# Index stage of a graph network pipelined over graphs, with the count loads moved into the attention stage

**Profiler page.** One profiled execution on the slowest core, in us unless ns is written; L12 is line 12 of the kernel. 1 busy time (PEld: TensorE's weight loads), 2 busy tenths in 40 slices (PEclk: granted clock), 3 DMA queues, 4 the chain that ended last, 5 costly groups with the idle time before them and its releaser, 6 DMA issues. The chain is left out here.

```text
span 5467.4 us, 50922 instructions
## 1 busy us (share of the span) xinstructions
PE 2483.5 (45%) x16403; PEld 1552.4 (28%) x16403; DVE 4018.2 (73%) x7742; ACT 1508.5 (28%) x2347; POOL 1616.7 (30%) x1533
## 2 busy tenths in 40 slices
PE   1111158876776876776776776776400000000005
PEld 0101126543443444444444444444300000000003
DVE  6776626588689689689689689689682799998752
ACT  1333316443343343343343343343300000000000
POOL 0111100034034034034034034034267830288331
PEclk5555559787787787787777787777755555555555
DMA  2323111021021021021021021021012640011000
GB/s 59 92 92 92 54 23 30 10 47 27 6 46 27 9 45 24 11 41 29 12 41 27 18 41 28 16 37 26 13 21 46 56 26 0 8 22 21 10 10 21
DMA packets 232002, 173.01 MB, mean 32 GB/s; under 512 B 179060, under 2 KB 179124, under 8 KB 231348
## 3 DMA queue, kind: packets, MB, share of 16 engines
q0 software_dynamic: 51072, 63.94, 7.5%
q1 hardware_dynamic: 82848, 95.21, 6.3%
q10 hardware_dynamic: 97812, 10.56, 2.4%
HBM read 139.46 MB, written 30.13 MB: 31 GB/s over the span
## 5 line engine op out<-in xcount | busy, mean ns | idle before, releaser
L779 POOL DMA_INDIRECT slots<-graph_table,n_index x798 | 787.8, 987 | 2375.6 <-DMA feature_table<-k_h 1256.0
L829 PE MATMUL ps_att<-kT,qT 64*128 64x512 f32 x2048 | 761.7, 881 | 786.0 <-DVE neg_max L1053 764.9
L904 ACT ACTIVATE prob<-neg,neg_max 128x1024 f32<-128x1024 f32 x512 | 588.4, 1149 | 1124.2 <-DVE neg_max L1053 1122.1
L1053 DVE CUSTOM_DVE_ANT_0 neg<-ps_att,bias_t 128x1024 f32<-128x1024 f32 x512 | 606.1, 1221 | 256.6 <-PE ps_att L829 233.8
L1646 PE MATMUL ps_mlp<-k_ident,mix 128*64 128x128 f32 x64 | 15.3, 420 | 1440.9 <-ACT mix L1666 1440.9
L910 ACT COPY probT<-ps_att 128x1024 f32<-128x1024 f32 x512 | 515.0, 1006 | 560.1 <-PE ps_att L840 559.3
L840 PE MATMUL ps_att<-k_ident,prob 128*128 128x128 f32 x4096 | 633.5, 304 | 56.0 <-ACT probT L910 56.0
L840 PEld LDWEIGHTS ps_att<-k_ident,prob 128*128 128x128 f32 x4096 | 505.5, 156 | 393.8 <-issue 363.4
L829 PEld LDWEIGHTS ps_att<-kT,qT 64*128 64x128 f32 x2048 | 244.0, 256 | 1056.5 <-DVE neg_max L1053 814.7
L852 PE MATMUL ps_att<-probT,vals 128*64 128x128 f32 x8192 | 517.9, 280 | 8.8 <-ACT probT L910 8.8
L1427 POOL DMA_INDIRECT gvals<-feature_table,n_index x309 | 390.5, 1264 | 402.8 <-DVEq L1509 308.9
(11 more groups left out here) (210 smaller groups left out, 4675.7 us busy)
## 6 DMA issues: line engine op xcount, KB each, us to landing
iadj<-in_adj SPq DMA_DIRECT2D x64, 512.0 KB, 4.2
adj_t<-in_adj SPq DMA_DIRECT2D x64, 512.0 KB, 3.7
row<-ranked_rows SPq DMA_DIRECT2D x56, 256.0 KB, 2.7
slots<-graph_table,n_index POOLq DMA_INDIRECT x798
gvals<-feature_table,n_index POOLq DMA_INDIRECT x309, 2.7
top_row<-ranked_rows SPq DMA_DIRECT2D x88, 32.0 KB
gstage<-feature_table,n_index POOLq DMA_INDIRECT x151, 2.7
k_x<-in_x SPq DMA_DIRECT2D x8, 256.0 KB, 6.1
```

The source lines that it names most:

```text
L779: nc.gpsimd.indirect_dma_start(out=slots[n % 2][:, s * S.C:(s + 1) * S.C], out_offset=None, in_=d["graph_table"][b], in_offset=bass.Indire ...
L829: last = nc.tensor.matmul(bank(2 * e + half), qT[r:r + S.D, hp, i * P:(i + 1) * P], kT[r:r + S.D, hp, half * BANK:(half + 1) * BANK], star ...
L904: nc.scalar.activation(prob[e][:], neg[e][:], ACT.Exp, scale=-1.0, bias=neg_max[u][:, h:h + 1], accum_out=row_sum[u][:, h:h + 1]).then_inc ...
L1053: nc.vector.tensor_tensor_reduce(out=neg[e][:], in0=bank(2 * e, 2), in1=bias_t[u][:], scale=-1.0, scalar=3.0e38, op0=ALU.add, op1=ALU.min, ...
```

**Timings so far.**

- time, median of 3 runs: 5467.49 us (5465.41 to 5469.45)
- profiled execution: time / span: 5469.23 / 5467.4 us
- busy: VectorE: 4018.2 us (73%)
- busy: TensorE matmul: 2483.5 us (45%)
- busy: ScalarE: 1508.5 us (28%)
- busy: GpSimd: 1616.7 us (30%)
- index stage: first adjacency load to the last count-derived operation: 63.5 to 735 us of the span

**Computes.**

```python
neigh = (adj_ > 0) & ~eye
rank = cumsum(neigh, -1) - neigh;  nb = neigh.sum(-1)
skip = max(where(nb > 10, (nb + 1) // 2, 1), 1)
rem  = neigh & (skip > 1) & (rank % skip == skip - 1) & mask
rem  = rem | swapaxes(rem, 1, 2)
nd   = where(rem, 0, adj_) > 0           # kept neighbours, and the node itself
s    = sort(where(nd, x, inf), axis=2);  nv = nd.sum(2)
for tau, w in zip((0.25, 0.5, 0.75), (0.25, 0.5, 0.25)):
    pos = tau * max(nv - 1, 0)           # quantile position among nv values
    agg = agg + w * interpolate(s, pos)
```

**Patch.**

- VectorE's program is cut into `rank_neighbours`, `find_removed` and `place_rows`. Graph b+1 is ranked between the removed edges of graph b and its thinned rows; the positions of graph b-1 are made after the removed edges of graph b.
- ScalarE centres graph b+1 between the counting and the sign passes of graph b.
- `order`, `worth`, `centre`, `radius`, `ahead` and `below` have two buffers. The values that ScalarE writes only for their sums go to `order` and `worth`.
- `worth` is computed ahead of the small operations on the degrees.
- The 96 loads of the counts, and the operations that make `n_at` of them (`find_positions`), move into the attention stage: the loads behind its first loads, the operations behind the listing of the first two row tiles of graph 0. ScalarE waits for `at_made` before it uses `n_at`.

```diff
-        order = buf("iorder", [P, S.T, S.N], FP16)
-        worth = buf("iworth", [P, S.T, S.N], FP16)
+        order = [buf(f"iorder{w}", [P, S.T, S.N], FP16) for w in range(2)]
+        worth = [buf(f"iworth{w}", [P, S.T, S.N], FP16) for w in range(2)]
...
@@ index stage, scalar
+            def centres(b):
                 for k in range(S.T):
                     n = b * S.T + k
                     act.wait_ge(order_masked, n + 1)
                     after(act, rem_made, n - 1)
-                    nc.scalar.activation(cent[k % 2][:], order[:, k, :], ACT.Abs, bias=centre[:, k:k + 1]).then_inc(centred, 1)
+                    nc.scalar.activation(cent[k % 2][:], order[b % 2][:, k, :], ACT.Abs, bias=centre[b % 2][:, k:k + 1])\
+                        .then_inc(centred, 1)
+
+            centres(0)
+            for b in range(S.B):
                 for k in range(S.T):
                     act.wait_ge(thinned, b * S.T + k + 1)
-                    last = nc.scalar.activation(keep[:, k, :], thin[b % 2][:, k, 0:S.N], ACT.Sign,
+                    last = nc.scalar.activation(order[b % 2][:, k, :], thin[b % 2][:, k, 0:S.N], ACT.Sign,
                                                 accum_out=degs[:, b * S.T + k:b * S.T + k + 1])
                 last.then_inc(counted, 1)
+                if b + 1 < S.B:
+                    centres(b + 1)
                 act.wait_ge(key_turned, b + 1)
                 for k in range(S.T):
-                    last = nc.scalar.activation(order[:, k, :], bank(KB, 2), ACT.Sign, bias=below[:, k:k + 1],
-                                                accum_out=ahead[:, k:k + 1])
+                    last = nc.scalar.activation(worth[b % 2][:, k, :], bank(KB, 2), ACT.Sign, bias=below[b % 2][:, k:k + 1],
+                                                accum_out=ahead[b % 2][:, k:k + 1])
                 last.then_inc(placed, 1)
...
@@ index stage, vector
+            def find_removed(b):
                 after(v, both_done, b * S.T)
                 for k in range(S.T):
                     v.wait_ge(centred, b * S.T + k + 1)
-                    nc.vector.tensor_scalar(rem[:, k, :], cent[k % 2][:], radius[:, k:k + 1], None, ALU.is_equal)\
+                    nc.vector.tensor_scalar(rem[:, k, :], cent[k % 2][:], radius[b % 2][:, k:k + 1], None, ALU.is_equal)\
                         .then_inc(rem_made, 1)
+
+            def place_rows(b):
+                v.wait_ge(placed, b + 1)
+                nc.vector.tensor_scalar(places[:, graph(b)], ahead[b % 2][:], 0.5, 0.5 * (S.N - 1), ALU.mult, ALU.add)
+                v.drain()
+                nc.vector.tensor_copy(sb["place"][:, graph(b)], places[:, graph(b)])
+                v.drain().then_inc(place_made, 1)
+
+            rank_neighbours(0)
+            for b in range(S.B):
+                find_removed(b)
+                if b:
+                    place_rows(b - 1)
+                if b + 1 < S.B:
+                    rank_neighbours(b + 1)
                 if b >= 2:
                     v.wait_ge(scattered[b % 2], 16 * S.T * (b // 2))
                 for k in range(S.T):
                     n = b * S.T + k
                     v.wait_ge(both_done, n + 1)
...
                     v.drain().then_inc(thinned, 1)
                     v.sem_inc(both_read, 1)
                 v.wait_ge(counted, b + 1)
...
                 v.drain().then_inc(key_made, 1)
-                v.wait_ge(placed, b + 1)
-                nc.vector.tensor_scalar(places[:, graph], ahead[:], 0.5, 0.5 * (S.N - 1), ALU.mult, ALU.add)
...
+            place_rows(S.B - 1)
...
@@ attention stage, sync
             load_row(0, 1)
             load_top(0)
             load_top(1)
+            for b in range(S.B):
+                sp.dma_start(ranked[:, b * TILES:(b + 1) * TILES][:, :, None], d["ranked"][b][P:S.N, S.N:S.N + 1]
+                             .rearrange("(t p) o -> p t o", p=P), allow_slow_non_contiguous=True).then_inc(counts_ready, 16)
+                for k, u in enumerate(top_units(S.B)):
...
@@ attention stage, scalar
                         if i == 0:
+                            act.wait_ge(at_made, 1)
                             after(act, weighed, b - 1)
...
@@ attention stage, vector
+            def find_positions():
+                v.wait_ge(counts_ready, 16 * S.B * (1 + len(TOPS)))
+                nc.vector.tensor_copy(count[:], ranked[:])
+                v.drain()
+                for q, tau in enumerate(TAUS):
+                    nc.vector.tensor_scalar(sb["at"][:, q, :], count[:], 1.0 - tau, tau, ALU.mult, ALU.add)
+                v.drain()
+                for q in range(len(TAUS)):
+                    nc.vector.tensor_tensor(sb["at"][:, q, :], sb["at"][:, q, :], sb["caps"][:], ALU.subtract)
+                v.drain().then_inc(at_made, 1)
+                yield 2.0
...
+                if b == 0 and i == 0:
+                    yield from find_positions()
                 if b:
                     for t in range(SORTED[i], SORTED[i + 1]):
                         yield from sort_tile(b - 1, t)
```

More of the change, by code:

```diff
@@ L429, in index_phase @@
         thin = [buf(f"ithin{w}", [P, S.T, S.N + 1], FP16) for w in range(2)]
-        deg, odd, wide, skip, centre, radius, key, ahead, below = (
-            buf("i" + n, [P, S.T]) for n in ("deg", "odd", "wide", "skip", "centre", "radius", "key", "ahead", "below"))
+        deg, odd, wide, skip, key = (buf("i" + n, [P, S.T]) for n in ("deg", "odd", "wide", "skip", "key"))
+        centre, radius, ahead, below = ([buf(f"i{n}{w}", [P, S.T]) for w in range(2)]
+                                        for n in ("centre", "radius", "ahead", "below"))
         deg_i = buf("ideg_i", [P, S.T], INT32)
@@ L437, in index_phase @@
         top, top1 = buf("itop", [P, 1]), buf("itop1", [1, 1])
-        ranked = buf("iranked", [P, S.B * TILES + TOP], FP16)
-        count = buf("icount", [P, S.B * TILES + TOP])
         ps = ctx.enter_context(nc.psum_tensor("ps_index", [P, 8 * BANK], FP32))
@@ L444, in index_phase @@
         names = ("adj_read", "order_masked", "centred", "rem_made", "both_done", "both_read",
-                 "thinned", "counted", "key_made", "key_turned", "placed", "place_made", "top_made", "top_turned", "counts_ready")
+                 "thinned", "counted", "key_made", "key_turned", "placed", "place_made", "top_made", "top_turned")
         adj_read, order_masked, centred, rem_made, both_done, both_read, thinned, counted, key_made, key_turned, placed, \
-            place_made, top_made, top_turned, counts_ready = (sem("i_" + n) for n in names)
+            place_made, top_made, top_turned = (sem("i_" + n) for n in names)
         scattered = [sem(f"i_scattered{w}") for w in range(2)]
@@ L450, in index_phase @@
         HALVES = S.N // BANK
-        LOADS = S.B * (1 + TOP)
         @block.sync
@@ L461, in _ @@
                 sp.wait_ge(scattered[w], 16 * S.T * (S.B // 2))
[L462 to L470, removed]
         @block.gpsimd
@@ L506, in _ @@
         def _(act):
-            for b in range(S.B):
+            def centres(b):
                 for k in range(S.T):
@@ L525, in _, with rank_neighbours @@
         def _(v):
-            for b in range(S.B):
-                graph = slice(b * S.T, (b + 1) * S.T)
+            graph = lambda b: slice(b * S.T, (b + 1) * S.T)
+            def rank_neighbours(b):
                 for k in range(S.T):
@@ L534, in _ @@
                     v.drain()
-                    nc.vector.tensor_tensor_scan(order[:, k, :], keep[:, k, :], keep[:, k, :], 0.0, ALU.add, ALU.max)
+                    nc.vector.tensor_tensor_scan(order[b % 2][:, k, :], keep[:, k, :], keep[:, k, :], 0.0, ALU.add, ALU.max)
                 v.drain()
-                nc.vector.tensor_copy(deg[:], order[:, :, S.N - 1])
+                nc.vector.tensor_copy(deg[:], order[b % 2][:, :, S.N - 1])
+                after(v, placed, b - 1)
+                for k in range(S.T):
+                    nc.vector.tensor_tensor(worth[b % 2][:, k, :], keep[:, k, :], sb["back"][:], ALU.mult)
                 v.drain()
                 nc.vector.tensor_copy(deg_i[:], deg[:])
+                for k in range(S.T):
+                    own_block = worth[b % 2][:, k, k * P:(k + 1) * P]
+                    nc.vector.tensor_tensor(own_block, own_block, sb["back_own"][:, k, :], ALU.add)
                 v.drain()
@@ L547, in _ @@
                 v.drain()
-                nc.vector.tensor_tensor(wide[:], wide[:], sb["mask"][:, graph], ALU.mult)
-                nc.vector.tensor_scalar(radius[:], skip[:], 0.25, 1.0, ALU.mult, ALU.add)
-                nc.vector.tensor_scalar(centre[:], skip[:], -0.75, None, ALU.mult)
+                nc.vector.tensor_tensor(wide[:], wide[:], sb["mask"][:, graph(b)], ALU.mult)
+                nc.vector.tensor_scalar(radius[b % 2][:], skip[:], 0.25, 1.0, ALU.mult, ALU.add)
+                nc.vector.tensor_scalar(centre[b % 2][:], skip[:], -0.75, None, ALU.mult)
                 v.drain()
```

(34 more changed lines are left out.)

**Effect.** Faster: a run takes 1.5% less time than it did.

| | before | after |
|---|---|---|
| time, median of 4 runs each | 5466.45 us (5464.62 to 5469.45) | 5381.61 us (5376.01 to 5390.05) |
| span of the profiled execution | 5467.4 us | 5376.1 us |
| busy: VectorE | 4018.2 us (73%) | 4018.3 us (75%) |
| last graph's row positions made, us of the span | 668.4 | 629.8 |
| first `hT` of the attention, us of the span | 736.4 | 647.0 |

After is 0.9846 of before, with a 95% interval of 0.9829 to 0.9863: 84.8 us gained. The forecast was 5377 us, with a range of 5362 to 5394. VectorE does the same work for the same time, so the gain consists of waits. In the profiled executions (5469.23 and 5378.14 us) 38.6 us are gained by the end of the last graph's index work, and 50.8 us more by the start of the attention. From there to the end 1.9 us more are gained (91.3 in all).

A forecast was written before the change was run, and what follows sets the result against it. The prediction took the index stage to be bound by VectorE, which stops for other engines' steps. From 5467 us it took 51 for the counts and 39 for the pipeline: 5377 us, range 5362 to 5394.

The forecast's parts named there:

- The counts: End of index stage: 96 count loads, moved into the attention, hide their 53 us wait less 1.4 us; about 51 us gained.
- TensorE's sums: Index stage, before the thinned rows: sums start a whole ranking ahead of their reader, so all 24.7 us of waiting go.
- The row positions: Index stage, wait for positions: hardly shortens, about 8.4 of 11.0 us a graph stay; 7 x 2.6 = 18 us gained.
- the pipeline: Index stage, overlapping successive graphs: waits for sums and positions shrink, removed rows wait more; together about 39 us gained.
- The removed edges: Index stage, removed-edge rows: the second removed row now waits too, 7 x 0.55 = 4 us lost.
- The way it could have ended slower: Attention: count loads come over 100 us later than reckoned, VectorE stands, other loads queue; about 5480 us, slower given 0.03.

**Why the prediction was right.**

**The main cause.** The change took two separate groups of waits off VectorE, the engine whose waits lengthen the index stage and put off the start of the attention: those for the index stage's other engines, and the 52.9 us for the counts. VectorE's busy time is the same before and after (4018.2 and 4018.3 us). With the index pipeline alone the kernel took 5426.16 us, with the move of the count loads alone 5418.52 us, against 5464.63 us for the kernel before in those comparisons. The two gains, 38.5 and 46.1 us, add up to 84.6 us; the whole change gained 84.8 us (5466.45 to 5381.61 us), or 83.0 us against those same 5464.63.

**The counts.** The forecast was that the 96 loads, some 52 us of issue on SyncE, would be over before VectorE, busy with the scores' maxima and the listing of neighbours, came to read them, and that about 51 us would be gained. That is what the trace shows: the last issue ended at 711.4 us of the span and VectorE read the counts at 728.4 us, with no wait. With the loads made twice, a wait of 35.2 us appeared and one run took 5417.64 us, so the loads are not free wherever they stand; there is room for some 16 us more of them, and a longer list would come back as waiting. The term was a little too large: a gap of 4.0 us stayed between VectorE's last operation of the index stage and the first load of the attention. That the attention would begin as soon as the loads were out of the way had not been looked at. Up to the attention's start 50.8 us are gained, and the operations that make the quantile positions, 1.5 us from 728.4 to 729.9, come off that: about 49 us by the trace, 46.1 in the run with this part alone, whose interval (0.9898 to 0.9931) is 18 us wide.

The Trainium skill, page "DMA: Bandwidth & Descriptors", section "Issuing engines are not separate DMA queues", says that the time to initiate a DMA is usually small relative to the DMA itself. For these loads it was not small: 88 of the 96 were issued 0.54 us apart (5.90 us for 11), and in the kernel before VectorE read the counts 1.2 us after the last issue ended. Of the 52.9 us, 51.3 were issue, as the first and the last issues of the kernel before show:

```profile
681.29 0.38 SPq L463 DMA_DIRECT2D iranked<-ranked_rows  x1
...
726.68 5.90 SPq L468 DMA_DIRECT2D iranked<-ranked_rows  x11
```

**TensorE's sums.** The forecast was that all 24.7 us of waiting for them would go, since TensorE now has a whole ranking to make them in. The wait fell to 0.9 us. But 4.5 us of it came back as idle time ahead of the same operations that no other engine ended (6.9 to 11.4 us), so the term was 19.4 us: where VectorE had stood for TensorE, it now shows its own gap of 0.2 us between one thinned row and the next.

**The row positions.** The forecast was that pipelining would hardly shorten this wait, 11.0 us a graph, because ScalarE now centres the next graph before its sign passes: 8.4 us would stay in seven graphs, and 18 us be gained. It stayed at 8.24 us, and 19.3 us were gained (88.0 to 68.7 us). The last removed row and the sign passes were reckoned to end 9.5 and about 18 us after the counting; they ended 8.8 and 17.1 us after it, so their distance held. Taking the pipeline to hide all it splits would have put 77 us here in place of 18. VectorE's program is in order, and it asks for the positions right after the removed edges, though the ranking behind them needs nothing of the sign passes for its first 27 us. With only that call moved behind the ranking, six of the eight waits vanished and the kernel took 5330.79 us, 50.8 us less than the changed one. The remaining 8.24 us were therefore a matter of where VectorE asks, and not of ScalarE being too slow for a graph.

**The removed edges.** The forecast lost 4 us here, as the second row of each graph would wait as well. The idle time rose by 1.1 us only (29.2 to 30.3 us). VectorE comes to the first row while ScalarE has already centred for 1.4 us, and the second waits 0.28 us and not 0.55.

**The sum.** The forecast for the pipeline was 39 us. The trace shows 38.6 us up to the last graph's positions: 19.4 us ahead of the thinned rows and 19.3 us ahead of the positions, less 1.1 us at the removed edges, make 37.6; 0.4 us is an earlier first ranking (66.7 for 67.2 us of the span), and about 0.6 us lies in small gaps. The sums' term was 5 us too large, and the other two were 1 and 3 us too pessimistic, so most of it cancelled: that the pipeline's sum came out within 1 us is in part luck. What is left is 5377 forecast against 5381.61 measured, no more than the spread of the runs after the change (5376.01 to 5390.05 us). Why that spread is wider than before (5464.62 to 5469.45) was not tried.

**The way it could have ended slower,** with the loads' traffic holding up the attention, did not come about: there is no wait for a row or adjacency load up to 900 us even with the loads made twice.

**What to carry to other kernels.**

When a stage is software-pipelined on an engine that works in order, cost each wait by two times: when the producer will be done in its new order, and when the consumer's program asks. Here a split that moved the producer's work behind another 8.4 us of its own left 8.24 of 11.0 us standing, and moving the question behind the next graph's ranking, 40 us of work, removed it in the six graphs that had a ranking to follow. Look there for other waits on the same producer: here a reused buffer asks for it 27 us into the ranking, which was late enough. A list of tiny loads costs its issue time on one queue; put it where the reader arrives later than the last issue, and reckon the margin, which was 16 us here.

**What the runs showed of the hardware.**

SyncE issued the small loads 0.54 us apart, both while no other engine of the core worked (5.90 us for 11 in the kernel before, from 681 to 733 us) and beside the attention's work (5.90 us for 11 after the change). Between VectorE's last operation of one stage and the first load of the next lay 4.0 us (641.9 to 645.9 us), though no loads were left between them. VectorE does not seem to end last there. The first load began 6.49 to 6.50 us after the start of GpSimd's last scatter (639.37 us here) in all four kernels without count loads at the end of the stage, but 3.68 us after VectorE's last operation with the count loads moved alone, and 3.95 to 3.96 us after it in the other three. In the kernel before, SyncE's first count load, which waits for the scatters, came 3.3 us after the start of the last one (678.00 to 681.29 us), so the scatters' landing explains about half of the 6.5 us. What fills the rest was not tried.
